# Decoder layer, 16 tiles of 512 tokens on one core: attention scores in four groups of 32 rows, exponentials per head on ScalarE with its own row sum

### Which function is being tuned?

```python
x = layernorm(x + attn(x))                    # causal softmax attention
x = layernorm(x + xattn(x, ctx))              # retention with a decay mask, group norm, gate
x = layernorm(x + ffn(x))                     # 32 experts of 64, the 4 best of each token
# attn
scores = einsum('bhqk,bhsk->bhqs', q, k) / sqrt(8)
attn = softmax(where(tril, scores, -inf), axis=-1)
attn_out = einsum('bhqs,bhsk->bhqk', attn, v)
# xattn
sim = einsum('bhnd,bhsd->bhns', q, k) * decay_mask
ret = einsum('bhns,bhsd->bhnd', sim, v)
```

### Which lines change?

Scores, similarities and all tiles behind them are made in four groups of 32 rows (4 heads each), for two pairs at a time (a "half"), into the four banks that the attention and the retention had two each of; the scores are out of a bank before the similarities of the same half are written to it, and the turned probabilities follow. q is multiplied by minus 1/sqrt(8) when it is copied out, the mask is positive, and VectorE takes the minimum of the negated scores. ScalarE takes one exponential per group, pair and head (64 elements), with the minimum as pointer bias and the row's sum as a second output; GpSimd's subtraction and VectorE's row sums are gone. The spread tiles of k and q have 4 heads by 256 tokens. The expert blocks are dealt out anew, the transpose of the gates goes to another bank and comes earlier, and on ScalarE the second norm's root moves ahead of the copies of the values.

In the loops of TensorE and ScalarE below the removed lines are left out.

```diff
-    HALVES = (1, 0)
+    HEADS4 = H // QUADS
+    HALF = TOK // 2
...
-        k_exp = sb("k_exp", [P, 2, 8, P])
+        k_exp = sb("k_exp", [P, 2, 4, TOK // 2])
         v_pad = sb("v_pad", [P, 2, PAIRS * QUADS, 4, 16])
-        probs = [sb(f"probs{g}", [P, 512]) for g in range(2)]
-        probsT = [sb(f"probsT{g}", [P, 512]) for g in range(2)]
-        row_max = sb("row_max", [P, 2, 8])
-        row_sum = sb("row_sum", [P, PAIRS, 2, 8])
+        probs = [sb(f"probs{g}", [P, 512]) for g in range(QUADS)]
+        probsT = [sb(f"probsT{g}", [P, 512]) for g in range(QUADS)]
+        row_min = sb("row_min", [P, QUADS, 8])
+        row_sum = sb("row_sum", [P, PAIRS, QUADS, 4])
...
+        BANKS = A + R
...
-        FILL = [("pair0", "scores", 0), ("pair0", "sims", 0), ("pair0", "ret", 0), ("pair0", "weighted", 1),
-                ("pair1", "scores", 1), ("pair1", "sims", 1), ("pair1", "ret", 1), ("pair1", "weighted", 0),
-                ("pair2", "scores", 1), ("pair2", "sims", 1), ("pair2", "ret", 1), ("pair2", "weighted", 0),
-                ("pair3", "scores", 1), ("pair3", "sims", 1), ("pair3", "ret", 1), ("pair3", "weighted", 0),
+        FILL = [("half0", "ret", 2),
+                ("half1", "scores", 2), ("half1", "sims", 2), ("half1", "probs", 1), ("half1", "ret", 1),
                 ("joint", "begin", 1), ("joint", "inverse", 1), ("joint", "project", 1),
-                ("joint", "variance", 1), ("joint", "late", 1), ("joint", "after", 1)]
+                ("joint", "variance", 1), ("joint", "late", 1), ("joint", "after", 1),
+                ("half0", "scores", 1), ("half0", "sims", 1)]
...
+            def scores(h):
+                for j in range(2):
+                    for r in range(QUADS):
+                        rows = slice(32 * r, 32 * r + 32)
+                        for b in range(2):
+                            last = mm(BANKS[r][b * S:(b + 1) * S, j * HALF:(j + 1) * HALF],
+                                      qT[rows, tokens(h, j, b)],
+                                      k_exp[rows, h, :, (2 * j + b) * S:(2 * j + b + 1) * S], start=True, stop=True)
+                        if j == 1:
+                            last.then_inc(pe_scores, 1)
+            def similarities(h):
+                for j in range(2):
+                    for b in range(2):
+                        for r in range(QUADS):
+                            rows = slice(32 * r, 32 * r + 32)
+                            for h2 in range(2):
+                                last = mm(BANKS[r][h2 * S:(h2 + 1) * S, (2 * j + b) * P:(2 * j + b + 1) * P],
+                                          k2T[rows, tokens(h, j, b)],
+                                          q2_exp[rows, h, h2:HEADS4:2, (2 * j + b) * S:(2 * j + b + 1) * S],
+                                          start=True, stop=True)
+                            if j == 1 and b == 1:
+                                last.then_inc(pe_sim, 1)
...
+                for h in range(2):
+                    part_ = f"half{h}"
+                    if h == 0:
+                        if f is not None:
+                            pe.wait_ge(sel_exp, f + 1)
+                        if t is not None:
+                            pe.wait_ge(q2_mul, 2 * t + 2)
+                            pe.wait_ge(v2_set, 4 * t + 4)
+                    elif t is not None:
+                        pe.wait_ge(ret_set, 2 * t + 1)
                     if a is not None:
+                        if h == 0:
                             wait_apart(pe, w_in, 16, qT_set, a + 1)
+                        else:
+                            pe.wait_ge(k_exp_set, 2 * a + 2)
+                            wait_apart(pe, w_in, 16, raw_set, 2 * a + 1)
+                        scores(h)
+                    if f is not None and h == 0:
+                        pe.wait_ge(gates_set, f + 1)
+                        tr(M[:, 0:P], gates[:, :, :], ident).then_inc(pe_gates, 1)
+                    fill(part_, "scores")
+                    if t is not None:
+                        if a is not None:
+                            pe.wait_ge(masked, 8 * a + 4 * h + 4)
+                        pe.wait_ge(k2_set, t + 1)
+                        wait_apart(pe, w_in, 16, q2_exp_set, 2 * t + h + 1)
+                        similarities(h)
+                    fill(part_, "sims")
+                    if g is not None and h == 0:
+                        from_experts(g, BLOCKS - 1)
+                    if t is not None and h == 0:
+                        if f is not None:
+                            pe.wait_ge(gatesT_set, f + 1)
                         mm(M[:, :], wgT, x1T[:, :], start=True, stop=True).then_inc(pe_gate, 1)
                     if a is not None:
+                        for r in range(QUADS):
+                            if t is not None:
+                                pe.wait_ge(decayed, 8 * t + 4 * h + r + 1)
+                            pe.wait_ge(exp_set, 64 * a + 32 * h + 8 * r + 8)
                             for c in range(4):
+                                last = tr(BANKS[r][:, c * P:(c + 1) * P], probs[r][:, c * P:(c + 1) * P], ident)
                             last.then_inc(pe_probsT, 1)
+                    if g is not None and h == 0:
                         pe.wait_ge(yT_set, g + 2)
                         for c in range(PAIRS):
                             last = tr(HB[0][:, c * P:(c + 1) * P], yT[:, c * P:(c + 1) * P], ident)
                         last.then_inc(pe_ytok, 1)
+                    fill(part_, "probs")
                     if t is not None:
+                        pe.wait_ge(decayed, 8 * t + 4 * h + 4)
+                        if a is not None:
+                            pe.wait_ge(probsT_set, 8 * a + 4 * h + 3)
+                        weighted_values(h, v2_pad, lambda q, j, b, e: simT[q][
+                            :, (4 * j + 2 * b + e) * S:(4 * j + 2 * b + e + 1) * S], R[0]).then_inc(pe_ret, 1)
                     if a is not None:
+                        pe.wait_ge(probsT_set, 8 * a + 4 * h + 4)
+                        weighted_values(h, v_pad, lambda q, j, b, e: probsT[q][
+                            :, (2 * j + e) * P + b * S:(2 * j + e) * P + (b + 1) * S], A[0]).then_inc(pe_attn, 1)
+                    if f is not None and h == 0:
                         hidden_of(f, 0)
+                    fill(part_, "ret")
...
-                    run(qT[:, :], M[:, :], ACT.Copy).then_inc(qT_set, 1)
+                    run(qT[:, :], M[:, :], ACT.Copy, scale=-SCALE).then_inc(qT_set, 1)
...
+                if f is not None:
+                    root(1, f)
...
+                    run(gatesT[:, :], M[:, 0:P], ACT.Copy).then_inc(gatesT_set, 1)
+                for h in range(2):
                     if a is not None:
+                        for r in range(QUADS):
+                            act.wait_ge(min_set, 8 * a + 4 * h + r + 1)
+                            for n in range(8):
+                                own = probs[r][:, n * S:(n + 1) * S]
+                                run(own, own, ACT.Exp, scale=-1.0, bias=row_min[:, r, n:n + 1],
+                                    accum_out=row_sum[:, 2 * h + n // HEADS4, r, n % HEADS4:n % HEADS4 + 1]
+                                    ).then_inc(exp_set, 1)
+                    if f is not None and h == 0:
+                        act.wait_ge(x2T_set, f + 1)
+                        if g is not None:
+                            act.wait_ge(pe_hid, 16 * g + 16)
+                        run(x2T_hi[:, :], x2T[:, :], ACT.Copy).then_inc(x2T_split, 1)
+                    if g is not None and h == 0:
                         act.wait_ge(pe_y, 16 * g + 16)
                         run(yT[:, :], Y[:, :], ACT.Copy).then_inc(yT_set, 1)
+                    if t is not None and h == 0:
+                        act.wait_ge(pe_gate, t + 1)
+                        run(sw[:, :], M[:, :], ACT.Exp, scale=-1.0, bias=gb_neg[:, :]).then_inc(sw_exp, 1)
                     if a is not None:
+                        for r in range(QUADS):
+                            act.wait_ge(pe_probsT, 8 * a + 4 * h + r + 1)
+                            run(probsT[r][:, :], BANKS[r][:, :], ACT.Copy).then_inc(probsT_set, 1)
+                    if t is not None and h == 0:
                         act.wait_ge(sw_exp, t + 1)
                         run(sw[:, :], sw[:, :], ACT.Ln, bias=one).then_inc(sw_log, 1)
                         act.wait_ge(sw_log, t + 1)
                         run(sw[:, :], sw[:, :], ACT.Exp, scale=-1.0).then_inc(sw_inv, 1)
                     if t is not None:
+                        act.wait_ge(pe_ret, 2 * t + h + 1)
+                        run(ret[:, h * HALF:(h + 1) * HALF], R[0][:, 0:HALF], ACT.Copy).then_inc(ret_set, 1)
                     if a is not None:
+                        act.wait_ge(pe_attn, 2 * a + h + 1)
```

(162 more changed lines are left out.)

60 lines of the change are left out of this document (6 added, 54 removed).

### What did one profiled run look like?

How to read it: one execution, slowest core, us unless ns; L and a number is a source line. 1 busy time by engine, 2 the same in 40 slices (tenths; PEclk the granted TensorE clock), 3 DMA queues, 4 the chain that set the end, 5 groups by cost and what they waited for, 6 DMA issues and landing times.

```text
span 1132.3 us, 23166 instructions
## 1 busy us (share of the span) xinstructions
PE 991.7 (88%) x8592; PEld 563.9 (50%) x8592; DVE 779.1 (69%) x1846; ACT 382.1 (34%) x851; POOL 465.0 (41%) x342
## 2 busy tenths in 40 slices
PE   4577798998989899898989989898989989898976
PEld 1244455464645455454545545454554646454543
DVE  1465777768686786868677777777677686867543
ACT  2343334233343423334343333334342333432100
POOL 4263634526162542627164362716345261623100
PEclk7588999999999999999999999999999999998978
DMA  4010441707053260706135170704417080532562
GB/s 159 1 30 1 99 82 37 153 18 170 0 127 61 65 123 28 160 9 140 38 83 104 30 157 9 159 19 106 81 41 147 16 171 0 118 60 58 104 126 44
DMA packets 59466, 88.76 MB, mean 78 GB/s; under 512 B 3376, under 2 KB 21936, under 8 KB 59184
## 3 DMA queue, kind: packets, MB, share of 16 engines
q1 hardware_dynamic: 59440, 88.41, 35.7%
HBM read 83.15 MB, written 5.24 MB: 78 GB/s over the span
## 4 chain that ended last, share of the span: by engine, by line
PE 57%; DVE 15%; POOL 9%; issue 9%; ACT 5%; DMA 3%; SPq 1%; DVEq 0%; POOLq 0%; ACTq 0%
PE expert_sum L353 14%; PE hid L339 6%; PE attn L457 5%; POOL q_exp L840 4%; PE attn L493 4%; PE attn L323 4%; PE hid L341 3%; PE hid L340 3%; PE ret L482 3%; PE ret L323 3%; DVE probs L778 2%; DVE hidden L675 2%; POOL probs L860 2%; DMA gate_bc<-gate_rows 2%; ACT v_pad L538 2%
## 5 line engine op out<-in xcount | busy, mean ns | idle before, releaser
L353 PE MATMUL expert_sum<-hidden,vals_sb 128*128 128x512 f32 x512 | 270.4, 610 | 32.3 <-DVE hidden L675 32.2
L675 DVE SCALAR_TENSOR_TENSOR hidden<-hid,gate_bc 128x512 f32<-128x512 f32 x256 | 174.9, 684 | 116.8 <-PE hid L341 106.0
L860 POOL TENSOR_TENSOR probs<-probs,row_max 128x512 f32<-128x512 f32 x128 | 133.4, 1043 | 243.8 <-DVE row_max L781 243.8
L840 POOL TENSOR_TENSOR k_exp<-kT,const 128x1024 f32<-128x1024 f32 x64 | 120.8, 1898 | 255.7 <-ACT kT L561 255.7
L597 ACT ACTIVATE probs<-probs 128x512 f32<-128x512 f32 x128 | 80.7, 630 | 256.5 <-POOL probs L860 256.5
L339 PE MATMUL hid<-x2T_hi,keys_hi 128*128 128x512 f32 x256 | 148.6, 580 | 0.8 <-DVE h_tok L801 0.8
L778 DVE TENSOR_TENSOR probs<-attn,const 128x512 f32<-128x512 f32 x128 | 87.4, 683 | 78.1 <-PE attn L457 78.1
L353 PEld LDWEIGHTS expert_sum<-hidden,vals_sb 128*128 128x128 f32 x512 | 94.1, 191 | 70.5 <-DVE hidden L675 43.4
L840 POOL TENSOR_TENSOR q_exp<-q2T,const 128x1024 f32<-128x1024 f32 x64 | 120.7, 1896 | 6.1 <-PE ret L482 4.9
L493 PE MATMUL attn<-const,probs 128*128 128x128 f32 x512 | 76.2, 287 | 41.0 <-ACT probs L597 41.0
L493 PEld LDWEIGHTS attn<-const,probs 128*128 128x128 f32 x512 | 60.1, 145 | 88.6 <-ACT probs L597 66.5
(11 more groups left out here) (105 smaller groups left out, 1321.7 us busy)
## 6 DMA issues: line engine op xcount, KB each, us to landing
gate_bc<-gate_rows SPq DMA_DIRECT2D x32, 1024.0 KB, 16.1
gate_bc<-gate_rows SPq DMA_DIRECT2D x64, 256.0 KB, 4.5
gate_bc<-gate_rows SPq DMA_DIRECT2D x32, 512.0 KB, 8.6
xT<-in_x_turned SPq DMA_DIRECT2D x16, 256.0 KB, 2.6
x_tok<-in_x SPq DMA_DIRECT2D x16, 256.0 KB, 3.0
cT<-in_ctx_turned SPq DMA_DIRECT2D x16, 256.0 KB, 2.7
out<-out_tok SPq DMA_DIRECT2D x16, 256.0 KB, 14.6
gate_bc<-in_keys SPq DMA_DIRECT2D x1, 1024.0 KB, 10.0
```

Of the source, the lines that this page charges most:

```text
L353: mm(Y[:, :], vals_sb[:, k, :], hidden[k % 2][:, :], start=(k == 0), stop=(k == BLOCKS - 1)).then_inc(pe_y, 1)
L675: v.scalar_tensor_tensor(out=hidden[k % 2][:, :], in0=HB[k % 2][:, :], scalar=0.0, in1=gate_bc[:, k, :], op0=ALU.max, op1=ALU.mult).then_i ...
L840: gp.tensor_tensor(dst[:, p % 2, :, :], heads, pick, ALU.mult).then_inc(done, 1)
L860: gp.tensor_tensor(s, s, top, ALU.subtract).then_inc(shifted, 1)
```

### What were the times without the change?

| What | Value |
|---|---|
| Time, median of 3 runs | 1133.95 us (1133.49 to 1134.45) |
| Time of the profiled execution, its span | 1134.06 us, 1132.3 us |
| TensorE busy, matmuls | 991.7 us, 88% |
| VectorE busy | 779.1 us, 69% |
| GpSimd busy | 465.0 us, 41% |
| ScalarE busy | 382.1 us, 34% |
| Mean granted TensorE clock | 0.961 |
| 64 us of the steady state (576 to 640 us): PE, DVE, ACT, POOL busy | 59.38, 47.13, 23.58, 28.83 us |
| GpSimd's subtraction of the maximum (L860), 128 times | 133.4 us |
| VectorE's row sums (L796), 128 times | 83.1 us |
| TensorE's longest wait, for exponentials (L493) | 41.0 us |

### What did the forecast say?

TensorE was taken to bound the steady state. Small TensorE and root savings against exponentials at 0.36 us, with break-even about 0.31, gave about 45 us slower: 1180 us, range 1085 to 1270, slower at 0.66.

### What happened to the run time?

Change in run time: +4.9%.

The changed kernel takes 1189.58 us (median of 4 runs, 1188.77 to 1192.3) against 1134.2 us for the kernel before. The ratio is 1.0493, with a 95% interval of 1.0474 to 1.0512: it is 4.9% slower. The profiled execution took 1192.3 us, with a span of 1190.3 us.

The account below looks back on a forecast made before the run.

Parts of the forecast that it names:

- Two opposed parts: TensorE saves about 2 us a turn from four row groups; ScalarE's softmax gets 32 exponentials of 64 elements per half.
- The price of one exponential: ScalarE, 64 elements with pointer bias: 0.25 us if the sum is free, 0.35 with it, 0.55 without overlap; 0.36 likeliest.
- the path that the prediction named: Exponentials stand ahead of the half's last transpose; x2T_hi, yT, the gate and probsT queue behind them on ScalarE.
- The slope: Every further 0.05 us per exponential costs 1.6 us a half, 3.2 a turn, near 45 us over 14 to 15 turns.
- the break-even: Price of one ScalarE exponential at which the change neither gains nor loses: about 0.31 us.
- The step that was mis-sized: At 0.30 us each, ScalarE's exponentials end some 12 us after the scores start, about when TensorE lacks other work.
- the earlier root on ScalarE: The second norm's root, moved ahead of the value copies, saves perhaps 0.8 us a turn.
- The term "no gain" for the similarities: TensorE's similarities: no gain counted from four row groups, as 64 smaller matmuls must be loaded per half.
- the layout's gain: Score loop: four row groups halve the score matmuls' 92.6 us; TensorE saves about 2 us a turn, the root perhaps 0.8.
- The rival that fell: Theory B, posed after the result: shared banks and VectorE's new order cost the time; no chance given.

### Why was the prediction right?

The main cause is the length of the 1024 small exponentials on ScalarE, and of that the read of the accumulator which hands out each row's sum. It adds 0.09 us to each exponential (0.332 us from one to the next instead of 0.239). With the sums left out and everything else of the change in place, the kernel took 1110.66 us instead of 1189.58, while the kernel before took 1134.3.

- **Two opposed parts.** The prediction put a gain for TensorE against a longer softmax on ScalarE, and forecast 1180 us. Run apart, the four groups with the old softmax took 1099.31 us (35 us gained), and the new exponentials in the old layout took 1294.85 us (160 us lost). Together they lose 55 us, since in the new layout the exponentials cost 90 us and not 160.

- **The price of one exponential.** From 630 ns at 512 elements, 205 at 4, about 90 for the pointer bias and an overlap of 0.1 us, the prediction had 0.25 us without a sum and took 0.36 as likeliest with one. Measured: 0.239 us without, 0.332 with. So the price of 0.36 was 0.03 too high, and its make-up was right: the sum is an instruction of its own, 187 ns long, that overlaps its exponential by about half. The Trainium skill, ScalarE: Activation LUTs, section "What ACT_TABLE_LOAD costs", gives an ACTIVATE with pointer bias 280 ns + 0.833 ns per element, and 93 ns of overlap between neighbours; an estimate from these figures is 333 ns for 64 elements, and 240 from one to the next. The rows agree (334 ns, 0.239 us).

- **Where a turn pays for it.** The sums lengthen the first half's exponentials from 7.65 to 10.61 us. Behind them on ScalarE stand two copies for the experts (x2T_hi and yT), the gate's exponential and the copies of the turned probabilities, and the weighted sums (probabilities and similarities times the values) need those copies. The weighted sums start 17.66 us after the scores with the sums and 14.71 without, so the 2.96 us reach TensorE in full. The half becomes 4.30 us longer (24.83 for 20.53), the rest being the weighted sums at a lower clock. This is the path that the prediction named, but it named it for both halves. In the second half those two copies and the gate are not in the queue, and in none of 11 turns with the sums does the timeline show TensorE waiting for ScalarE there.

- **What the sums cost in all.** In the trace 11 full turns take 750.60 us with the sums (score starts at 275.13 and 1025.73 us) and 694.64 without (253.19 and 947.83): 5.09 us a turn, 56 us. Of the 5.09 us, 2.96 are the longer exponentials of the first half; the rest goes with a lower granted clock of TensorE (0.93 over these turns instead of 0.97, busy for 630.4 us instead of 596.8), which the prediction did not have. The turns before that stretch lost 21.9 us and those behind it 8.1: 86 us between the two traces, 79 between the medians.

- **The slope came out, the break-even did not.** The prediction said 45 us for every further 0.05 us and a break-even at 0.31. From 0.239 to 0.332 us the time rose by 78.9 us, 43 us per 0.05. That agreement is partly luck: both halves were to pay, one did, and the lower clock and the turns outside the steady state made up for the other. A line between the two runs crosses 1134.3 us near 0.27 (an estimate; no run lies between). The step that was mis-sized is that at 0.30 us the exponentials would end some 12 us after the scores start, about when TensorE runs out of other work. They start 3.89 us after the scores, so 32 of 0.30 us would end about 13.5 us after them (an estimate); and at 0.239 us ScalarE and TensorE were already done together: without the sums, TensorE's last matmuls in front of the weighted sums ran from 583.65 to 584.25 us, and the weighted sums, which need the copies, began at 584.32. From there on a longer exponential of that half is paid in full.

- **The number was close by luck.** Nor does 0.31 follow from the prediction's own steps: 2.8 us gained in a turn (2 on TensorE, 0.8 from the earlier root on ScalarE, which no run tested alone) and a loss of 3.2 us per 0.05 us that begins at 0.30 cross near 0.34, and 0.36 would then cost about 15 us and not 45. With 0.31 as stated, the measured 0.332 us would have given about 1155 us. A break-even set too high and a price of 0.36 set too high came to 1180, near 1189.58.

- **The term "no gain" for the similarities was wrong.** The prediction counted none, with 64 smaller similarity matmuls to load in a half. With the four groups and the old softmax, the 64 MATMUL instructions of two pairs ran from 565.77 to 566.91 us, when the next matmul began: 1.14 us, where the 16 of one pair had taken 1.04 (594.10 to 595.14 before), both at a granted clock of 1.00. TensorE's busy time fell by 97 us (991.7 to 895.1) in that run, but the kernel by 35 only: the new wait for masks (40 us) and the longer one for expert blocks (87 us for 32) took away some 95 us, and the wait for exponentials gave back 33 (7.5 us for 41.0). The prediction had put the layout's gain at 2.8 us a turn and had neither the larger saving nor the new waits; measured were 2.0 us a turn (63.1 for 65.1, where it had put the turn before at about 63), so the size came out by luck.

- **The rival that fell.** Another cause would have been the shared banks and VectorE's new order of masks, minima and expert blocks. The waits for VectorE head the list of the kernel after, but they are as long in every kernel with four groups: 85.7 and 40.3 us where one wide exponential took the place of eight, at 1092.59 us. They limit what the layout gains, and do not make the change slow. With the wide exponential, without the sums, and with the old softmax, 11 turns took 694 to 695 us each time: the layout's own length, 63.1 us a turn, under which an exponential of 0.239 us disappears and one of 0.332 does not.

### What carries over to other kernels?

A sum as by-product of an exponential is not free: count it as an instruction of its own behind each exponential that hands one out (187 ns here, 0.09 us of it not hidden), and where rows are short compare it with one wide reduction on an engine that has time to spare. No run here joined the exponentials per head to VectorE's wide sums. When a change joins two parts, run each alone; here one gained 3% and the other lost far more, and the list of waits pointed at an engine that was the same in both. Work that is moved to an engine with much idle time still counts in full if other steps that the busy engine needs queue behind it there, as in the first half of a turn here; in the second half, where fewer did, TensorE did not wait for it.

### What did the runs show of the hardware that was not expected?

Loads of weights for tiles of 32 rows run beside each other. In the run with four groups and the old softmax, 64 loads fitted into the 1.14 us of the similarities, although a single one is listed at some 150 ns. The Trainium skill, TensorEngine Tiling (Array Packing), section "Key Properties", says that different tiles can load weights and multiply in parallel; the trace agrees.

A longer wait came with a lower clock behind it. Two views of stretches, first of the kernel after, then of the kernel without the sums (stretch, its length, busy us of PE, PEld, DVE, ACT and POOL with instructions, granted TensorE clock, DMA):

```profile
551.00:554.00 3.00, 0.71 (x33) 0.46 (x33) 3.00 (x6) 2.26 (x14) 0.00 (x0) 1.00 0.08 22
554.00:557.00 3.00, 3.00 (x57) 2.00 (x37) 3.00 (x7) 3.00 (x20) 0.00 (x0) 0.62 0.89 214
...
563.00:566.00 3.00, 1.30 (x26) 0.91 (x28) 1.73 (x9) 3.00 (x7) 2.96 (x2) 0.82 0.61 156
566.00:569.00 3.00, 3.00 (x121) 2.91 (x114) 0.96 (x5) 1.65 (x4) 1.95 (x3) 0.61 1.02 196
```

```profile
572.00:575.00 3.00, 1.02 (x3) 0.19 (x1) 3.00 (x6) 1.50 (x7) 0.00 (x0) 1.00 0.08 22
575.00:578.00 3.00, 2.69 (x69) 1.83 (x69) 3.00 (x6) 3.00 (x14) 0.00 (x0) 1.00 0.66 171
...
584.00:587.00 3.00, 2.94 (x134) 2.52 (x133) 2.58 (x11) 2.85 (x8) 2.74 (x3) 1.00 1.05 209
```

With the sums, TensorE was busy for 1.30 of 3 us while it waited for the copies, and then ran at a granted clock of 0.61, for most of the stretch at 1.2 instead of 2.4 GHz. The two weighted sums in it took 3.38 us of the chain (1.94 and 1.44) instead of 2.04 (1.10 and 0.94) without the sums, at 1.00. Those are the 1.34 us beside the 2.96.

The first fall, to 0.62, is not explained by a longer wait: the wait for the masks in front of it is 2.29 us in both timelines, behind the same matmuls, and without the sums the clock stayed at 1.00 in this turn. That fall cost little, since the expert block behind it waited 0.28 us for VectorE instead of 1.81. A third one, in the second half, stands behind a wait of 2.57 us for an expert block that both kernels have; there two matmuls took 2.07 us instead of 1.13. Nor is the clock always at 1.00 without the sums: of the 11 turns five took 62.5 us at 1.00, as the one shown, and six took 63.4 to 64.3 us at a mean of 0.95. Why it falls behind one wait and not behind an equal one stays open.

TensorE's busy time of the same work was 943.3 us with the sums and 899.4 without, so 44 of the 86 us between the two traces do not show as waiting at all.
